# Splitting the experts' weights on GpSimd in the first layer's output stage instead of in the selection stage

**Trace summary.** One profiled execution on the slowest core, in us unless ns is written; L12 is line 12 of the kernel. 1 busy time (PEld: TensorE's weight loads), 2 busy tenths in 40 slices (PEclk: granted clock), 3 DMA queues, 4 the chain that ended last, 5 costly groups with the idle time before them and its releaser, 6 DMA issues. The chain is left out here.

```text
span 1075.8 us, 15040 instructions
## 1 busy us (share of the span) xinstructions
PE 778.1 (72%) x4848; PEld 358.2 (33%) x4848; DVE 808.7 (75%) x1474; ACT 690.8 (64%) x1427; POOL 215.3 (20%) x227
## 2 busy tenths in 40 slices
PE   5787787787766897123024489999987399989996
PEld 2333333333332333000012112222216267656765
DVE  3999999999994742875977578799915657766776
ACT  3888888888985465221002158788862199869985
POOL 0000000000000000193002512412000056546654
PEclk8699999999999898656556569999978599999999
DMA  6123222132211500520000310120000000000000
GB/s 190 59 84 93 59 89 88 60 111 66 72 46 45 148 0 1 182 74 0 0 1 0 100 38 31 40 70 1 2 1 0 1 2 3 11 12 4 2 12 11
DMA packets 37996, 48.62 MB, mean 45 GB/s; under 512 B 4917, under 2 KB 29749, under 8 KB 37881
## 3 DMA queue, kind: packets, MB, share of 16 engines
q1 hardware_dynamic: 37768, 47.46, 14.4%
q10 hardware_dynamic: 144, 0.13, 0.0%
HBM read 30.74 MB, written 17.83 MB: 45 GB/s over the span
## 5 line engine op out<-in xcount | busy, mean ns | idle before, releaser
L775 DVE TENSOR_REDUCE neg_max<-PS 128x2 f32<-128x1024 f32 x128 | 149.9, 1220 | 30.6 <-PE PS L636 30.0
L1571 POOL CAST o<-o 128x512 f16<-128x512 f32 x144 | 120.7, 838 | 214.1 <-ACT o L1562 211.5
L727 ACT ACTIVATE exp_ring<-PS 128x512 f32<-128x512 f32 x256 | 133.7, 606 | 43.4 <-PE PS L666 43.4
L384 DVE TENSOR_REDUCE neg_max<-PS 128x2 f32<-128x1024 f32 x128 | 155.8, 1218 | 7.3 <-PE PS L263 7.3
L1631 DVE TENSOR_TENSOR o<-o 128x512 f16<-128x512 f32 x144 | 102.1, 718 | 56.8 <-POOL o L1571 35.8
L281 PE MATMUL PS<-ident,exp_ring 128*128 128x128 f32 x512 | 83.1, 286 | 46.8 <-ACT turned L343 46.0
L1523 PE MATMUL PS<-w_high,o 128*128 128x128 f16 x576 | 104.0, 219 | 7.0 <-DVE o L1631 7.0
L333 ACT ACTIVATE exp_ring<-PS,neg_max 128x512 f32<-128x512 f32 x128 | 88.7, 693 | 31.4 <-DVE neg_max L384 31.0
L1526 PE MATMUL PS<-w_high,o 128*128 128x128 f16 x576 | 103.8, 219 | 0.0
L1525 PE MATMUL PS<-w_low,o 128*128 128x128 f16 x576 | 103.8, 219 | 0.0
L281 PEld LDWEIGHTS PS<-ident,exp_ring 128*128 128x128 f32 x512 | 57.2, 144 | 130.4 <-DVE exp_ring L416 66.8
(11 more groups left out here) (212 smaller groups left out, 1492.6 us busy)
## 6 DMA issues: line engine op xcount, KB each, us to landing
q_scratch<-qk_parts SPq DMA_DIRECT2D x60, 128.0 KB, 1.8
k_scratch<-qk_parts SPq DMA_DIRECT2D x60, 128.0 KB, 1.8
q_stack<-q_scratch SPq DMA_DIRECT2D x17, 384.0 KB, 3.8
k_stack<-k_scratch SPq DMA_DIRECT2D x17, 384.0 KB, 4.6
qk_parts<-in_piwT SPq DMA_DIRECT2D x1, 2048.0 KB
w_stage<-in_fcT SPq DMA_DIRECT2D x8, 256.0 KB, 10.2
w_stage<-in_prT SPq DMA_DIRECT2D x8, 256.0 KB, 2.8
q_stack<-q_scratch SPq DMA_DIRECT2D x3, 512.0 KB, 3.5
```

What stands on the lines that cost most here:

```text
L384: nc.vector.tensor_reduce(M.nm0[:, n % 4, :], PS[:, bank:bank + 2, :], AX.X, ALU.max, negate=True)\
L727: nc.scalar.activation(M.Pr[:, n % RING, :], PS[:, 4 + n % 3, :], ACT.Exp, scale=A.scale).then_inc(exp_done, 1)
L775: nc.vector.tensor_reduce(cols, PS[:, bank:bank + 2, :], AX.X, ALU.max, negate=True).then_inc(freed, 1)
L1571: nc.gpsimd.tensor_copy(M.hh[n % Q][:], M.sq[n % Q][:]).then_inc(hi_done, 1)
```

**Old kernel.**

- time, median of 3 runs: 1082.27 us (1079.03 to 1085.14)
- profiled execution, its time: 1077.63 us
- its span: 1075.8 us
- busy: PE, DVE, ACT, POOL: 778.1, 808.7, 690.8, 215.3 us
- granted TensorE clock, mean: 0.87

**Task.**

```python
x = layernorm(x + L0_attn(x))   # differential attention, 8 heads, rms norm, @ Wout
x = layernorm(x + L0_ffn(x))    # three top-k selections per sequence, one row added to all its tokens
x = layernorm(x + L1_attn(x))   # 16 heads, rotary
x = layernorm(x + L1_ffn(x))    # router, top 2 of 8 experts, and a shared one

# L0_ffn, the selection
input_acts_seq = gelu(x @ input_patterns.T).mean(axis=1)           # 4 x 1024
top_input_acts, top_input_idx = top_k(input_acts_seq, 128)
process_acts = gelu(input_repr @ process_input_weights.T)          # 4 x 512, top 64
output_acts_seq = gelu(aggregated_value @ output_input_weights.T)  # 4 x 1024, top 128

# L1_ffn, the experts (8 and the shared one), whose weights are split here
def _mlp(x, w_fc, w_proj):
    return square(relu(x @ w_fc.T)) @ w_proj.T
```

**Patch.** The loads of the 18 chunks and their splitting move from `ffn` to `l0_output`. GpSimd alone does all three steps of a chunk: it scales into a temporary tile, casts that to float16 (the high half; this was ScalarE's, from the stage buffer), and subtracts. The halves get a buffer of their own for the whole program, and in the first attention the turned tiles and `Wqk` use that same buffer, which is dead after it. Eight stage buffers lie in the dead `q_stack`, the small tiles of the output stage in the dead `k_stack`, the temporary tiles in the dead `exp_ring`. GpSimd waits for its last subtraction at the end of the block.

```diff
--- before.py
+++ after.py
@@ -850,7 +850,12 @@
         x1T_c = sem("x1T_c")
         acts = sem("acts")
         gelu = sem("gelu")
+        w_st = [sem(f"w_st{i}") for i in range(M.NSTAGE)]
+        w_sc = sem("w_sc")
+        w_hi = sem("w_hi")
+        w_lo = sem("w_lo")
         block = ctx.enter_context(nc.Block())
+        NC = 2 * NX
 
         @block.sync
         def _(sp):
@@ -861,6 +866,28 @@
 
             sp.dma_start(M.x[:], M.x_dram.rearrange("(t p) d -> p t d", p=P)).then_inc(x_in, 16)
             M.load_ffn(sp)
+
+            for c in range(NC):
+                if c >= M.NSTAGE:
+                    sp.wait_ge(w_sc, c - M.NSTAGE + 2)
+                M.load_chunk(sp, c).then_inc(w_st[c % M.NSTAGE], 16)
+
+        @block.gpsimd
+        def _(pool):
+
+            nc.gpsimd.memset(M.wscale, WSCALE).then_inc(w_sc, 1)
+            pool.wait_ge(w_sc, 1)
+            for c in range(NC):
+                tmp, hi, lo = M.wtmp[:, c % 2, :], M.wh[:, c, :], M.wl[:, c, :]
+                pool.wait_ge(w_st[c % M.NSTAGE], 16 * (c // M.NSTAGE + 1))
+                if c >= 2:
+                    pool.wait_ge(w_lo, c - 1)
+                nc.gpsimd.tensor_tensor(tmp, M.wst[:, c % M.NSTAGE, :], M.wscale.broadcast_to([P, FF]), ALU.mult).then_inc(w_sc, 1)
+                pool.wait_ge(w_sc, c + 2)
+                nc.gpsimd.tensor_copy(hi, tmp).then_inc(w_hi, 1)
+                pool.wait_ge(w_hi, c + 1)
+                nc.gpsimd.tensor_tensor(lo, tmp, hi, ALU.subtract).then_inc(w_lo, 1)
+            pool.wait_ge(w_lo, NC)
 
         @block.vector
         def _(dve):
@@ -1102,41 +1129,13 @@
         xn = sem("xn")
         xnT = sem("xnT")
         xnT_c = sem("xnT_c")
-        w_in = [sem(f"w_in{i}") for i in range(M.NSTAGE)]
-        w_hi = sem("w_hi")
-        w_sc = sem("w_sc")
-        w_lo = sem("w_lo")
         l1_in = sem("l1_in")
         block = ctx.enter_context(nc.Block())
-
-
-        NC = 2 * NX
 
         @block.sync
         def _(sp):
             M.load_l1(sp, l1_in)
-            for c in range(NC):
-                if c >= M.NSTAGE:
-
-                    sp.wait_ge(w_lo, c - M.NSTAGE + 1)
-                M.load_chunk(sp, c).then_inc(w_in[c % M.NSTAGE], 16)
             sp.wait_ge(l1_in, 16 * M.n_l1)
-
-        @block.gpsimd
-        def _(pool):
-            nc.gpsimd.memset(M.wscale[:], WSCALE).then_inc(w_sc, 1)
-            pool.wait_ge(w_sc, 1)
-            for c in range(NC):
-                pool.wait_ge(w_in[c % M.NSTAGE], 16 * (c // M.NSTAGE + 1))
-                if c >= 2:
-
-                    pool.wait_ge(w_lo, c - 1)
-                nc.gpsimd.tensor_tensor(M.wtmp[:, c % 2, :], M.wst[:, c % M.NSTAGE, :],
-                                        M.wscale[:].broadcast_to([P, 512]), ALU.mult).then_inc(w_sc, 1)
-                pool.wait_ge(w_sc, c + 2)
-                pool.wait_ge(w_hi, c + 1)
-                hi, lo = (M.wh[:, c, :], M.wl[:, c, :])
-                nc.gpsimd.tensor_tensor(lo, M.wtmp[:, c % 2, :], hi, ALU.subtract).then_inc(w_lo, 1)
 
         @block.tensor
         def _(pe):
@@ -1190,10 +1189,6 @@
                 act.wait_ge(repT, count)
                 nc.scalar.activation(M.colb[:, 0:nt * B], PS[:, 6, 0:nt * B], ACT.Copy).then_inc(repT_c, 1)
 
-
-            for c in range(NC):
-                act.wait_ge(w_in[c % M.NSTAGE], 16 * (c // M.NSTAGE + 1))
-                nc.scalar.activation(M.wh[:, c, :], M.wst[:, c % M.NSTAGE, :], ACT.Copy, scale=WSCALE).then_inc(w_hi, 1)
             take_cols(NTI, 1)
             act.wait_ge(lin, 1)
             nc.scalar.activation(M.rowa[:, 0:N_PROC], PS[0:B, 0, :], ACT.Gelu).then_inc(lin_g, 1)
@@ -1705,13 +1700,22 @@
 
         M.piwT = M.qk[:].rearrange("p h a b c -> p (h a b c)").bitcast(F32).rearrange("p (n c) -> p n c", c=N_PROC)
 
+
+        NW = NX * FF
+        M.wz = sb("w_halves", [P, 2 * NW])
+        wzh = M.wz[:].bitcast(F16)
+        M.wh, M.wl = (wzh[:, 2 * NW * i:2 * NW * (i + 1)].rearrange("p (c n) -> p c n", n=FF) for i in range(2))
+
         with ExitStack() as l0:
             def sb0(name, shape, dt=F32):
                 return l0.enter_context(nc.sbuf_tensor(name, shape, dt))
 
+
+            wz = M.wz
+            M.turned = wz[:, 0:8192].rearrange("p (g j k q) -> p g j k q", g=2, j=2, k=4)
+            M.Wqk = wz[:, 8192:9216].rearrange("p (h k c) -> p h k c", h=4, k=2)
             M.o = sb0("o0", [P, H0 // 2, T])
-            M.turned = sb0("turned", [P, 2, 2, 4, S])
-            M.Wqk, M.Wv = sb0("Wqk", [P, 4, 2, P]), sb0("Wv", [P, 512])
+            M.Wv = sb0("Wv", [P, 512])
             M.s1, M.s2, M.cc = sb0("s1", [P, B, 4, P]), sb0("s2", [P, 8]), sb0("cc", [P, 8])
             M.nm0 = sb0("neg_max0", [P, 4, 2])
             M.lam, M.lamp = sb0("lam", [P, 4, DH0]), sb0("lamp", [P, 2, DH0])
@@ -1728,13 +1732,17 @@
             attention0(nc, M)
 
             M.Wout = M.Wv[:].rearrange("p (h n) -> p h n", n=D)
-            spare = M.turned[:].rearrange("p g j k q -> p (g j k q)")
+            spare = M.Ks[:].rearrange("p a b -> p (a b)").bitcast(F32)
             M.blk, M.spread = spare[:, 0:32], spare[:, 512:1024]
             M.yT = [spare[:, 1024 + 512 * i:1536 + 512 * i] for i in range(2)]
             M.s1T = [spare[:, 2048 + 512 * b:2560 + 512 * b] for b in range(B)]
+            M.NSTAGE = 8
+            M.wst = M.Qs[:].rearrange("p a b -> p (a b)").bitcast(F32).rearrange("p (c n) -> p c n", n=FF)
+            M.wscale = spare[:, 32:33]
             ring = M.Pr[:].rearrange("p a b -> p (a b)")
             M.sqb = [ring[:, 2048 * i:2048 * (i + 1)].rearrange("p (h q) -> p h q", h=4) for i in range(2)]
             M.rmsb = [ring[:, 4096 + 512 * i:4096 + 512 * (i + 1)] for i in range(2)]
+            M.wtmp = ring[:, 6144:7168].rearrange("p (c n) -> p c n", n=FF)
             M.junk = [ring[:, 5120 + 512 * i:5120 + 512 * (i + 1)] for i in range(2)]
             vn, vv = (v[:].rearrange("p a b -> p (a b)") for v in (M.Vn, M.V))
             M.patT, M.oiwT = vn[:, 0:N_IN], vn[:, N_IN:2 * N_IN]
@@ -1749,6 +1757,14 @@
                 for dst, src in pairs:
                     sp.dma_start(dst, src).then_inc(M.ffn_in, 16)
             M.load_ffn, M.n_ffn = load_ffn, 7
+
+            def load_chunk(sp, c):
+                e, dst = c % NX, M.wst[:, c % M.NSTAGE, :]
+                if c < NX:
+                    return sp.dma_start(dst, I["fcT"][e] if e < NE else I["sfcT"])
+                w = I["prT"][e] if e < NE else I["sprT"]
+                return sp.dma_start(dst.rearrange("p (f d) -> p f d", d=D), w.rearrange("(f p) d -> p f d", p=P))
+            M.load_chunk = load_chunk
             l0_output(nc, M)
 
         if debug == "x1":
@@ -1757,7 +1773,6 @@
             def sb1(name, shape, dt=F32):
                 return l1.enter_context(nc.sbuf_tensor(name, shape, dt))
 
-            M.wh, M.wl = sb1("w_high", [P, 2 * NX, FF], F16), sb1("w_low", [P, 2 * NX, FF], F16)
             M.Wo1 = sb1("Wo1", [P, D])
             M.rT = sb1("routerT", [P, NE])
             M.tri = sb1("tri", [P, NE * NE])
@@ -1775,9 +1790,6 @@
                 M.aggT = sbf("aggT", [D_PV, B])
                 M.res = sbf("res", [B, D])
                 M.xn = [sbf(f"xn{i}", [P, TPB, D]) for i in range(2)]
-                M.NSTAGE = 10
-                M.wst, M.wtmp = sbf("w_stage", [P, M.NSTAGE, FF]), sbf("w_scaled", [P, 2, FF])
-                M.wscale = sbf("w_scale", [P, 1])
 
                 def load_l1(sp, sem):
 
@@ -1793,13 +1805,6 @@
                                          I["band"][row:row + 1].broadcast_to([4, 8, 4 * S])).then_inc(sem, 16)
                 M.load_l1, M.n_l1 = load_l1, 10 + 2 * B
 
-                def load_chunk(sp, c):
-                    e, dst = c % NX, M.wst[:, c % M.NSTAGE, :]
-                    if c < NX:
-                        return sp.dma_start(dst, I["fcT"][e] if e < NE else I["sfcT"])
-                    w = I["prT"][e] if e < NE else I["sprT"]
-                    return sp.dma_start(dst.rearrange("p (f d) -> p f d", d=D), w.rearrange("(f p) d -> p f d", p=P))
-                M.load_chunk = load_chunk
                 ffn(nc, M)
             if debug == "x2":
                 return M
@@ -1817,8 +1822,7 @@
                     attention1(nc, M)
                     if debug == "o1":
                         return M
-                NW = NX * FF
-                wh, wl = (w[:].rearrange("p c n -> p (c n)") for w in (M.wh, M.wl))
+                wh, wl = (w.rearrange("p c n -> p (c n)") for w in (M.wh, M.wl))
                 M.fch, M.prh, M.fcl, M.prl = wh[:, 0:NW], wh[:, NW:2 * NW], wl[:, 0:NW], wl[:, NW:2 * NW]
                 with ExitStack() as po:
                     def sbp(name, shape, dt=F32):
```

**Estimate beforehand.** VectorE was taken to set the selection stage's pace, with its multiplies and layer norms on the output stage's path. A saving of 0.5 us and 1.5 us of contention summed to +1 us: 1,083 us, range 1,078.5 to 1,090.

**Effect.** Run time went up by 0.82%.

The changed kernel took 1091.22 us (median of 14 runs, 1086.7 to 1094.99) against 1082.77 us of the kernel before (14 runs, 1076.17 to 1086.01). The ratio is 1.0082, 95% interval 1.0061 to 1.0103: slower by 0.8%, or 7 to 11 us. The profiled execution of the changed kernel has a span of 1091.9 us.

What follows compares the result with a forecast made beforehand.

Steps and rivals of the forecast that it cites:

- The saving in the selection stage: Selection stage: without GpSimd's work, the mask behind the first top-k falls from 1,699 to 1,211 ns, worth 0.5 us.
- The weights' splitting: Output stage: 18 chunks at about 3.24 us take GpSimd 58.3 us, from about 365 to 423 us, not holding the end.
- The stage's end: Output stage: taken to have ended at 430.6 us, leaving some 7 us behind GpSimd's end at 423.
- the contention between GpSimd and VectorE in the output stage: Output stage: GpSimd beside VectorE's multiplies and layer norms on every batch's path adds an estimated 1 to 2 us.
- The number of operands: Output stage: most VectorE instructions read one SBUF operand, unlike the mask that grew by 0.49 us; hence 1 to 2 us.
- The strongest way to slower: Output stage: GpSimd's instructions stretch by 1.4, take 82 us, end at 447, hold the end by 16 us; about 1,098 us.

**Why the prediction was wrong.**

It said 1,083 us, no change that counts, with a range to 1,090; the kernel took 1091.22 us.

What held. The saving in the selection stage was named and sized rightly: the mask behind the first top-k went from 1,699 to 1,211 ns, and the rest of the stage kept its length (108.2 us in both, in part by chance: within it 1.6 us were lost and 1.6 us won). The weights' splitting did fit into the output stage: GpSimd was forecast to end at 423 us and ended at 420.3, well ahead of the stage's end, so it never held that end. That this end came out so close is partly luck: GpSimd began at 367.2 us, not 365, and needed 2.95 us a chunk, not 3.24, mostly as its cast took 0.65 us, not the 0.84 us taken from the experts' stage. The stage's end had been misread, without harm: the 430.6 us is how long GpSimd had sat idle, not a moment, and the stage's last instruction begins at 432.69 us, so there was some 2 us more room.

What failed is one step: the contention between GpSimd and VectorE in the output stage, put at 1 to 2 us because most of VectorE's instructions there read only one operand from SBUF. It cost 7.8 us in the layer norms' instructions alone, and the profiled stage grew by 10.9 us. The number of operands was the wrong test. The instruction that lost most, the layer norm's last one (subtract the mean, multiply by the inverse deviation, 128 x 128 float32), has a single tensor input in SBUF and its output there. Four of them per batch took 1.11 us before and 3.5 to 4.2 us beside GpSimd in the first three batches, as only one got through per GpSimd instruction of 0.6 to 1.2 us. The fourth batch's four, behind GpSimd's last instruction, took 1.11 us as before. The weights' loads do not explain it: the third batch's four took 3.50 us with a DMA share of at most 0.01. With GpSimd pausing during the layer norms, all else as in the changed kernel, the sixteen were back at 4.5 us instead of 12.3, the stage was back at 89.8 us instead of 100.5, and the kernel took 1078.28 us. With the layer norm reading from PSUM instead, and GpSimd running through it, they took 5.5 us and the kernel 1084.46 us. With GpSimd's instructions cut in half they took 8.3 us and the kernel 1085.85 us. That is the main cause: VectorE's SBUF-to-SBUF tensor_scalar waits for the end of the GpSimd instruction under way, on the path of three of the four batches.

The Trainium skill (SBUF — State Buffer, Who interferes with whom) describes the port pair that VectorE shares with GpSimd as an exclusive lock, held for a whole instruction, and lists `tensor_scalar` among the instructions that can take it; an instruction with at most one SBUF input outside the two-port modes (in which VectorE streams one tensor through both of its ports) does not contend. The Trainium skill (VectorE: DVE Perf Modes, What auto-detection actually checks) says the two-port mode needs source and output in SBUF. The traces agree: a mean of 0.34 us without GpSimd and 0.83 us with it when the layer norm reads SBUF (over all sixteen, four of them undisturbed), 0.40 us with it when it reads PSUM, and the multiplies that read PSUM kept 0.69 us.

The sum: +7.8 us are the sixteen instructions themselves. The other 3.1 us are put down to TensorE's clock, for which the forecast had no term. From one layer norm to the next the first three batches grew by 4.2, 3.5 and 3.5 us, each 1.1 us more than its four instructions (3.1, 2.4 and 2.4 us). This comes with TensorE's longer wait for the tokens (12.1 instead of 4.7 us), behind which its granted clock was 0.66, 0.69 and 0.74 in three stretches that had 1.00 before, and its matmuls longer: the gelu's 35.5 instead of 33.7 us, the two transposes' 7.9 instead of 5.2 us. With the halved instructions, where those stretches kept a clock of 1.00, the stage grew by just the 3.8 us that the layer norms lost. No run held the clock while the wait stayed as long, so the clock's share is read from these stretches and not isolated. Less the mask's 0.5 us, +10.4 us remain, inside the interval of the measured ratio (7 to 11 us).

The strongest way to slower was seen on the wrong engine: GpSimd's instructions were to stretch by 1.4 and hold the stage's end. GpSimd needed 2.95 us a chunk, less than the 3.24 us of the forecast, and VectorE did the waiting.

**What to carry to other kernels.**

An idle engine is not free to use: ask which of the other engine's instructions on the path cannot run beside it. For GpSimd next to VectorE, those were here `tensor_scalar` from SBUF to SBUF, and instructions that take two tensors from SBUF; the reciprocal and the statistics, which read SBUF too, were not slowed. A row of short ones pays one GpSimd instruction each: four that take 1.11 us alone took 3.5 to 4.2 us. If the work has to be there, let GpSimd pause over that stretch (1078.28 us here), read the operand from PSUM (1084.46 us), or cut GpSimd's instructions short (1085.85 us); without any of these it was 1091.22 us.

**What the runs showed of the hardware.**

- The wait goes by turns, not by share: one short VectorE instruction (0.34 us alone) per GpSimd instruction. Halving GpSimd's instructions brought the loss from 7.8 to 3.8 us while GpSimd's busy time rose by 7 us.
- Either engine can be the one that waits: a two-input addition of VectorE took 1.54 us when it started 0.05 us behind a GpSimd instruction, but 0.69 us when it started 0.09 us ahead of one, which then took 1.49 instead of 1.04 us. The recorded starts alone do not decide it: a tensor_scalar that started 0.05 us ahead of a GpSimd instruction (371.85 against 371.90 us) still took 1.29 us.
- Not touched by GpSimd: the statistics (0.87 us for four with and without it), the reciprocal (3.35 us), MAX8 (1.22 us), and the instructions here that read one tensor from SBUF and one from PSUM (0.69 us).
- GpSimd's cast of 128 x 512 float32 to float16 takes 0.61 us undisturbed; in the experts' stage, where VectorE subtracts one SBUF tensor from another meanwhile, the same cast has a mean of 0.84 us. That the subtractions cause this was not tried.
